# Three PSUM banks of query scores in place of two, and one bank shared by sums, turned outputs and maxima

**Trace summary.** The page is one execution under the profiler, slowest core; times in us unless marked ns, Lnnn a source line. Parts: engine busy times, 40 slices in busy tenths (PEclk is TensorE's granted clock), DMA queues, the critical chain, the costliest instruction groups (busy, mean ns, idle before and its releaser), DMA issues. The chain is left out here.

```text
span 1851.4 us, 26348 instructions
## 1 busy us (share of the span) xinstructions
PE 1491.7 (81%) x8584; PEld 832.6 (45%) x8584; DVE 970.7 (52%) x3624; ACT 734.9 (40%) x1555; POOL 481.7 (26%) x1187
## 2 busy tenths in 40 slices
PE   3887898888888898767668878988988888886775
PEld 1464465435633474323324644733465344643333
DVE  6233666464556547656314245665546484475662
ACT  1232354353444434444422323553534353344443
POOL 1011133141233213333301012243312242142332
PEclk9899898899989998788878988988998889987788
DMA  5003211312022220422010042222220223013220
GB/s 159 1 1 44 27 23 20 42 23 34 1 27 28 26 27 1 52 33 33 7 31 1 2 51 27 28 26 28 27 27 2 32 22 46 7 16 44 30 30 12
DMA packets 59160, 50.84 MB, mean 27 GB/s; under 512 B 9939, under 2 KB 56326, under 8 KB 59014
## 3 DMA queue, kind: packets, MB, share of 16 engines
q1 hardware_dynamic: 55734, 43.54, 18.7%
q10 hardware_dynamic: 3280, 5.52, 0.9%
HBM read 8.40 MB, written 2.10 MB: 6 GB/s over the span
## 5 line engine op out<-in xcount | busy, mean ns | idle before, releaser
L1050 DVE CUSTOM_DVE_ANT_0 ps<-ps,mask 128x512 f32<-128x512 f32 (+3 forms) x1024 | 484.0, 513 | 361.1 <-PE ps L1084 357.5
L838 ACT ACTIVATE prob<-ps 128x384 f32<-128x384 f32 (+1 forms) x768 | 389.9, 527 | 431.5 <-PE ps L1084 427.2
L729 POOL TENSOR_SCALAR_AFFINE_SELECT prob<-prob 128x128 f32<-128x128 f32 (+1 forms) x768 | 269.5, 356 | 818.5 <-ACT prob L838 810.5
L1084 PE MATMUL ps<-krep,qrep 96*128 96x512 bf16 (+3 forms) x1024 | 287.8, 324 | 147.2 <-DMA krep<-kpart 70.6
L1084 PE MATMUL ps<-qrep,krep 99*128 99x512 bf16 (+3 forms) x1024 | 284.5, 321 | 10.9 <-ACT prob L838 8.9
L1084 PEld LDWEIGHTS ps<-krep,qrep 96*128 96x128 bf16 x1024 | 95.2, 102 | 393.7 <-DVE qmax L1050 219.0
L1084 PE MATMUL ps<-dispt,rw_sb 128*128 128x512 f32 x448 | 205.0, 606 | 0.4
L1084 PE MATMUL ps<-prob,vaug 128*9 128x512 f32 (+3 forms) x2048 | 189.3, 469 | 0.0
L1050 DVE DVE_READ_ACCUMULATOR2_ANT qmax<- 128x1 f32 x1024 | 144.9, 142 | 0.0
L1084 PEld LDWEIGHTS ps<-dispt,rw_sb 128*128 128x128 f32 x448 | 85.1, 194 | 100.9 <-issue 96.1
L1084 PEld LDWEIGHTS ps<-qrep,krep 99*128 99x128 bf16 x1024 | 93.2, 103 | 50.4 <-ACT prob L838 30.1
(11 more groups left out here) (171 smaller groups left out, 1807.6 us busy)
## 6 DMA issues: line engine op xcount, KB each, us to landing
qrep<-qpart SPq DMA_DIRECT2D x288, 64.0 KB
krep<-kpart SPq DMA_DIRECT2D x288, 64.0 KB
ew_sb<-L_ffn_eW ACTq DMA_DIRECT2D x1, 2048.0 KB, 12.7
x<-L_attn_x SPq DMA_DIRECT2D x8, 256.0 KB, 3.6
out<-x SPq DMA_DIRECT2D x8, 256.0 KB, 5.4
rw_sb<-L_ffn_rW ACTq DMA_DIRECT2D x1, 1024.0 KB, 5.7
qrep<-mrow SPq DMA_DIRECT2D x64, 12.0 KB
rw_sb<-L_ffn_rW ACTq DMA_DIRECT2D x1, 256.0 KB, 2.8
```

The lines of the kernel that those rows point to most:

```text
L729: pool.affine_select(out=v, in_=v, compare_op=ALU.is_ge, fill=0.0, base=0, pattern=blocks_of + [[1, P]], channel_multiplier=-1).then_inc(c ...
L838: act.activation(prob[:, k % PRING, PROB_AT[b]:PROB_TO[b]], bank(B0 + score_bank(k, b), 0, width(b)), ACT.Exp).then_inc(ex, 1)
L1050: ins = dve.tensor_tensor_reduce(out=v, in0=v, in1=mask[:, T - size:T], scale=1.0, scalar=LOWEST, op0=ALU.add, op1=ALU.max, accum_out=qmax ...
L1084: return pe.matmul(o, left, right, start=start, stop=stop, skip_group_check=True)
```

**Starting point.**

| what | value |
|---|---|
| profiled execution, its own time | 1852.97 us |
| span of its trace | 1851.4 us |
| TensorE matmul (PE) busy | 1491.7 us, 81% |
| TensorE weight load (PEld) busy | 832.6 us, 45% |
| VectorE (DVE) busy | 970.7 us, 52% |
| ScalarE (ACT) busy | 734.9 us, 40% |
| GpSimd (POOL) busy | 481.7 us, 26% |
| mean granted TensorE clock | 0.895 |
| maxima, 1024 masked reductions | 484.0 us, mean 513 ns |
| reading their accumulators, 1024 | 144.9 us, mean 142 ns |

**Task.**

```python
x = x + 0.5 * ffn0(layernorm(x))          # router, top 2 of 8 experts, capacity 80
x = x + attn0(layernorm(x))               # causal softmax attention, low-rank projections
x = x + 0.5 * ffn0(layernorm(x))
x = x + 0.5 * ffn1(layernorm(x))          # token mixing, sigmoid gate, squared relu
x = x + attn1(layernorm(x))               # softmax attention, mask by chunks of 64
x = x + 0.5 * ffn1(layernorm(x))
# attention: scores = q k^T / sqrt(8); scores masked to -inf; softmax(scores) @ v; @ Wo
```

**Change tried.** Query scores get banks 0 to 2, one for each b; key scores 3 and 4, side steps 5 and 6. Bank 7 holds the weighted sums of a unit, then its turned outputs, then the turned maxima of a unit ahead. The three parts of the weighted sums are taken in the three ticks of one head instead of in one tick each of three heads; the outputs are turned in the next head. The maxima are turned, copied and sent two heads before their use instead of four. The ring of probabilities has 5 places instead of 6. The diff is whole but for one line of the setup, which clears bank 7 instead of 6.

```diff
@@ -35,7 +35,7 @@
 NPART = 3
 ROWS_S = 96
 ROWS_E = ROWS_S + NPART
-PRING = 6
+PRING = 5
 MROWS = NPART * UNIT * NT
 NEG = -1e30
 LOWEST = -3e38
...
@@ -407,10 +407,10 @@
 
         MAX_AT = UNIT - LEAD
         WEIGH_AT = UNIT
-        TAKE_AT = WEIGH_AT + NB - 1
-        TURN_AT = WEIGH_AT + NB
+        TAKE_AT = WEIGH_AT
+        TURN_AT = WEIGH_AT + 1
         NORM_AT = TURN_AT + 1
-        AHEAD = (TURN_AT - MAX_AT) // UNIT
+        ROWS_AT = MAX_AT + 2
 
         def starts(n, at):
 
...
@@ -568,7 +568,7 @@
                 elif step[0] in FILLS:
                     fills.append(step)
         nth = {step: i for i, step in enumerate(fills)}
-        A0, B0, PV, TB, S0 = 0, 2, 6, 7, 4
+        A0, B0, S0, PV = 0, NB, NB + 2, NB + 4
 
         x_in = sem_ring("x_in", GROUP)
         x_done = sem_ring("x_done", GROUP)
...
@@ -625,9 +625,9 @@
 
             return S0 + nth[step] % 2
 
-        def score_bank(k, b):
-
-            return (NB * k + b) % 2
+        def key_bank(k, b):
+
+            return B0 + (NB * k + b) % 2
 
         def width(b):
             return PROB_TO[b] - PROB_AT[b]
...
@@ -636,7 +636,7 @@
 
             return k // HALF % REP_RING, k % HALF
 
-        max_rows_ps = ps[:, TB * BANK:TB * BANK + P // 2].bitcast(BF16)
+        max_rows_ps = ps[:, PV * BANK:PV * BANK + P // 2].bitcast(BF16)
 
         with nc.Fori(0, ITERS) as it:
             def batch(t, i):
...
@@ -669,7 +669,7 @@
 
                     side = {"rep": lay_out, "store": store}
                     for n, b, steps in plan:
-                        u = starts(n, MAX_AT) if n is not None and b == 0 else None
+                        u = starts(n, ROWS_AT) if n is not None and b == 0 else None
                         if u is not None:
                             r, h = rep_of(UNIT * u)
                             sp.wait_ge(mt_sb, u + 1)
...
@@ -835,7 +835,7 @@
                         if k >= PRING:
                             act.wait_ge(pv_mm, NB * ((k - PRING) // UNIT) + b + 1)
                         act.wait_ge(sk_mm, NB * k + b + 1)
-                        act.activation(prob[:, k % PRING, PROB_AT[b]:PROB_TO[b]], bank(B0 + score_bank(k, b), 0, width(b)),
+                        act.activation(prob[:, k % PRING, PROB_AT[b]:PROB_TO[b]], bank(key_bank(k, b), 0, width(b)),
                                        ACT.Exp).then_inc(ex, 1)
 
                     def take_outputs(u):
...
@@ -867,9 +867,9 @@
                         for step in steps:
                             if step[0] in side:
                                 side[step[0]](*step[1:])
+                        if n is not None and b == 0 and (u := starts(n, ROWS_AT)) is not None:
+                            max_rows(u)
                         if n is not None and b == NB - 1:
-                            if (u := starts(n, MAX_AT)) is not None:
-                                max_rows(u)
                             if (u := starts(n, TAKE_AT)) is not None:
                                 take_outputs(u)
 
...
@@ -1046,7 +1046,7 @@
                             dve.wait_ge(max_parts, u - 1)
                         dve.wait_ge(sq_mm, NB * k + b + 1)
                         for qt, _, size, at in BANKS[b]:
-                            v = bank(A0 + score_bank(k, b), at, at + size)
+                            v = bank(A0 + b, at, at + size)
                             ins = dve.tensor_tensor_reduce(out=v, in0=v, in1=mask[:, T - size:T], scale=1.0, scalar=LOWEST,
                                                            op0=ALU.add, op1=ALU.max, accum_out=qmax[:, u % 2, j, qt:qt + 1])
                         ins.then_inc(sq_use, 1)
...
@@ -1054,7 +1054,7 @@
                     def normalize(u):
                         a, h = UNIT * u // NH, UNIT * u % NH
                         dve.wait_ge(yt_mm, u + 1)
-                        o = bank(TB).rearrange("p (t j c) -> p t j c", t=NT, j=UNIT)
+                        o = bank(PV).rearrange("p (t j c) -> p t j c", t=NT, j=UNIT)
                         link(dve.reciprocal(rden[:, u % 2, :, :], o[:, :, :, HD]))
                         if h == 0 and a > GROUP:
                             dve.wait_ge(*full("ya", a - 1))
...
@@ -1070,10 +1070,10 @@
                             "mix": mixed, "cv": mix_add, "add": add_attention, "o": add_projected}
                     for n, b, steps in plan:
                         if n is not None:
-                            if b == 0 and (u := starts(n, NORM_AT)) is not None:
-                                normalize(u)
                             if n + LEAD < HEADS:
                                 maxima(n + LEAD, b)
+                            if b == 2 and (u := starts(n, TURN_AT)) is not None:
+                                normalize(u)
                         for step in steps:
                             if step[0] in side:
                                 side[step[0]](*step[1:])
...
@@ -1240,10 +1240,10 @@
                         f = NB * k + b
                         if k % HALF == 0 and b == 0:
                             pe.wait_ge(laid[r], 16 * LAY_DMAS * (k // HALF // REP_RING + 1))
-                        if f >= 2:
-                            pe.wait_ge(sq_use, f - 1)
+                        if f >= NB:
+                            pe.wait_ge(sq_use, f - NB + 1)
                         for qt, _, size, at in BANKS[b]:
-                            ins = mm(bank(A0 + f % 2, at, at + size), qrep[0:ROWS_S, r, h, qt * P:(qt + 1) * P],
+                            ins = mm(bank(A0 + b, at, at + size), qrep[0:ROWS_S, r, h, qt * P:(qt + 1) * P],
                                      krep[0:ROWS_S, r, h, 0:size])
                         ins.then_inc(sq_mm, 1)
 
...
@@ -1256,7 +1256,7 @@
                         if f >= 2:
                             pe.wait_ge(ex, f - 1)
                         for _, kt, size, at in BANKS[b]:
-                            ins = mm(bank(B0 + f % 2, at, at + size), krep[0:ROWS_E, r, h, kt * P:(kt + 1) * P],
+                            ins = mm(bank(key_bank(k, b), at, at + size), krep[0:ROWS_E, r, h, kt * P:(kt + 1) * P],
                                      qrep[0:ROWS_E, r, h, T - size:T])
                         ins.then_inc(sk_mm, 1)
 
...
@@ -1266,8 +1266,10 @@
                         if b == 0 and u % (NH // UNIT) == 0:
                             pe.wait_ge(*took("v", a))
                         pe.wait_ge(cut, NB * (UNIT * u + UNIT - 1) + b + 1)
-                        if b == 0 and u:
-                            pe.wait_ge(pv_sb, u)
+                        if b == 0:
+                            pe.wait_ge(mt_sb, min(u + 2, UNITS))
+                            if u:
+                                pe.wait_ge(y_sb, u)
                         for _, kt, size, at in BANKS[b]:
                             at += PROB_AT[b]
                             for j in range(UNIT):
...
@@ -1277,18 +1279,15 @@
 
                     def max_rows(u):
                         pe.wait_ge(max_parts, u + 1)
-                        if u > AHEAD:
-                            pe.wait_ge(y_sb, u - AHEAD)
+                        if u >= 2:
+                            pe.wait_ge(y_sb, u - 1)
                         pe.transpose(max_rows_ps, qmp[:, u % 2, :], ident_b[:, :]).then_inc(mt_mm, 1)
 
                     def outputs(u):
                         pe.wait_ge(pv_sb, u + 1)
-                        pe.wait_ge(mt_sb, min(u + AHEAD + 1, UNITS))
-                        if u:
-                            pe.wait_ge(y_sb, u)
                         for t in range(NT):
                             of = NT - 1 - t if layer_of(UNIT * u // NH) else t
-                            ins = pe.transpose(bank(TB, t * P, (t + 1) * P), pvs[:, of * P:(of + 1) * P], ident[:, :])
+                            ins = pe.transpose(bank(PV, t * P, (t + 1) * P), pvs[:, of * P:(of + 1) * P], ident[:, :])
                         ins.then_inc(yt_mm, 1)
 
                     side = {"turn": norm_turned, "h1": router1, "h2": router2, "lg": router3, "lgt": logits, "pos": positions,
...
@@ -1304,15 +1303,12 @@
                         for step in steps:
                             if step[0] in side:
                                 side[step[0]](*step[1:])
-                        if n is not None and b == 1:
-                            for part in range(NB):
-                                if (u := starts(n, WEIGH_AT + part)) is not None:
-                                    weigh(u, part)
-                        if n is not None and b == NB - 1:
-                            if (u := starts(n, MAX_AT)) is not None:
-                                max_rows(u)
-                            if (u := starts(n, TURN_AT)) is not None:
-                                outputs(u)
+                        if n is not None and (u := starts(n, WEIGH_AT)) is not None:
+                            weigh(u, b)
```

(6 more changed lines are left out.)

**After the run.** Change in run time: +0.42%.

The change made the kernel slightly slower: 1855.65 us (median of 20 runs, 1849.34 to 1866.36) against 1850.22 us for the kernel before in the runs beside them (20 as well), ratio 1.0042 with a 95% interval of 1.0025 to 1.0059. The forecast was 1828 us.

What follows compares the result with a forecast made beforehand. TensorE, busy 81% of the span, was taken to lose time mostly to jittery waits for VectorE's maxima. 1853 - 50 (third bank) + 25 (later transfer), with 1 us lost and 1 us back, makes 1828 us, range 1792 to 1862.

Steps and rivals of the forecast that it cites:

- the weighted sums, now in one head of four, and the shared bank ... cost little: 1 us: Sums taken in one head of four, and one bank shared by users one turn apart: together 1 us lost.
- The half about the shared bank: Bank of sums, turned outputs and turned maxima: users one turn apart, so little cost, within the 1 us for both.
- The third bank: Query-score matmuls waiting for VectorE's maxima: a third fill of lead, about one turn of 0.8 us, gains 50 us.
- a real loss near 115 us: TensorE's wait for the maxima: true loss between 67.5 and 219.0 us, about half of which should go.
- Its example: A normalization of 1.20 us between two maxima on VectorE leaves TensorE idle for 1.48 us, the previous bank long filled.
- The rival that the prediction named: Lead becomes other VectorE waits (20 us gained), 14 copy-waiting places lose 3 us more each: 1875 us; no separate chance.
- The later transfer: Maxima sent two heads ahead queue behind 18 copies; TensorE stalls 5 us in four to six places, plus 25 us.
- The sum: Whole kernel: 1853 - 50 + 25, 1 us lost and 1 us back from earlier copies, makes 1828 us.

**Why the prediction was wrong.**

**What decided.** The main cause of the measured outcome is a cost that the prediction put at 1 us: the weighted sums of a unit, which the kernel before spread over three heads, are taken in the three ticks of one head. With the sums alone moved so in the kernel before, it lost 35.5 us (1887.03 against 1851.56 us, ratio 1.0206, interval 1.0179 to 1.0232). That is more than the third bank gives, 19 us: the change with two banks of query scores stood at 1.0146 of before, the change itself at 1.0042. The two sum to about 1.0% slower; the measured 0.42% leaves some 0.6% given back by the rest of the change. The cost of the sums was measured in the kernel before and not by undoing it in the change.

**The step that failed: "the weighted sums, now in one head of four, and the shared bank ... cost little: 1 us".** I counted matmuls, and their number is the same; their order was priced at next to nothing, without a reason. How it comes to cost 35.5 us is shown in part only. With the sums moved alone, the span grew by 32.1 us and TensorE's recorded busy time by 28.0 us for the same 8584 matmuls, its idle time by only 4. With the outputs turned and the side steps started two heads earlier as well, the kernel lost 41 us, and there the busy time fell by 10.1 us and the idle time grew by 47.7 us. What the two share is a lower clock. With the sums moved alone, the mean granted clock, the median over the runs, fell from 0.896 to 0.8795. That mean is between two levels, so the time at the lower one (1.2 GHz) is twice the missing share of the span: 2 x 0.104 x 1850 = 385 us before, 2 x 0.1205 x 1885 = 454 us after. Half of the 69 us more, 35 us, is what the work done in it would have saved at the higher level, and as much as the whole loss. The Trainium skill, "TensorE: Matmul & The Clock Gate", section "Terms", prices throttled time in the same way, by the share of the clock that is missing; by that rule the 69 us cost 35 us, and the 35.5 us measured in these runs agree. It is an accounting and not a proof of direction: the wait for the copies also rose, from 70.6 to 86.6 us, TensorE ran at the lower clock after stops such as one of 7.27 us, and no run held the clock fixed. Nor does it fit elsewhere as well. With the outputs turned earlier too, the clock (0.8825) accounts for 30 of 41 us; with two banks of scores in the change (0.889 against 0.897) for 18 of 28; and with only the transfer moved in the kernel before (0.900 against 0.897) it would give back 5 us where none were gained. That bunching the sums costs the time is shown; whether through the clock is argued.

**The half about the shared bank held.** That the bank of sums, outputs and maxima costs little was right in time, though the profile of the change shows 28.1 us of waiting for the normalized outputs. In the change with two banks of query scores that wait was 18.4 us. With the turned outputs given a bank of their own it was gone, yet the kernel was no faster (1.0182 against 1.0146), and the wait for the maxima of the scores rose from 81.5 to 102.9 us.

**The third bank: right in kind, mis-sized.** The prediction took about half of a real loss near 115 us, 50 us. The bank gave 19 us (1.04%, from 1.0146 with two banks of query scores in the change to 1.0042 with three). It took 97 us of idle time before weight loads and 41 us of idle array; the rest of those came back elsewhere, as the prediction said of part of them, but not of so much. Its example was also read high: where it has TensorE idle for 1.48 us, that is the weight load held back, and the array stood for 0.98 us. The rival that the prediction named had the bank at 20 us, which is what it gave, but put the loss on the copies, 42 us; the wait for them rose by 8 us in the change.

**The later transfer: seen, but its price was wrong.** The prediction put 25 us on the transfer of the maxima queueing behind 18 copies. In the change the wait was there as foreseen, 34.5 us, but moving the transfer alone in the kernel before gave a ratio of 1.0015 (0.9985 to 1.0046), at most 8.5 us. The waits for the copies and for the transfer together were 70.6 us there, just what the wait for the copies alone was before. The transfer was held by the copies in flight, for which TensorE would have waited four heads on. In the change, issuing it from ScalarE's queue left 28.9 us of the wait and slowed the kernel to 1873.89 us.

**Overlooked: the side steps.** The diff makes the outputs final two heads earlier, and the feed-forward steps are laid from there. The prediction did not see that these side steps move. Undoing that in the change cost 19 us (1875.11 us, ratio 1.0145), so the move was a gain there. Added to the sums moved in the kernel before, it lost 6 us.

**The sum.** Predicted: minus 50 for the bank, plus 25 for the transfer, 1 for the sums, 1828 us. Measured one by one: minus 19, about plus 3 with zero in its interval, plus 35. These give a kernel some 19 us slower than before. The change with the side steps put back was 27 us slower (ratio 1.0145), and the side steps take about 19 us off it. The parts were measured in different surroundings, and they do not simply add. The kernel before with sums, outputs and side steps in the same heads as in the change stood at 1.0239; the change with two banks of query scores, which adds the shared bank, the late maxima, the normalization behind the maxima of its tick and the ring of five, at 1.0146. These together gave back about 17 us, for which the prediction had 25 us of loss. So the agreement within some 8 us is partly luck.

**Open.** The change with its third bank and shared bank, but with the sums spread over three heads again, was not tried; it is what would tell whether the bank's 19 us can be had alone. The ring of five probabilities in place of six and the normalization behind the maxima of its tick were not run by themselves. Why the earlier side steps help in the change and not in the kernel before with its sums moved is not settled.

**What to carry to other kernels.**

When a change adds a buffer and pays for it by bunching other work, price the bunching first: 35.5 us for moving the same matmuls into one head of four were more than the 19 us of the buffer. A wait in the profile is not a cost until it is taken away or added by itself. Taking away a wait of 18.4 us for a shared bank did not make the kernel faster, as the engine then waited longer elsewhere; adding one of 28.3 us for a transfer cost at most 8.5 us, as the wait for the copies fell by as much. And where the place of one step is computed from a constant, look for what else is counted from it before the diff is taken at its face.

**What was not expected of the hardware.**

TensorE took 28.0 us more for the same 8584 matmuls when the weighted sums were bunched into one head of four, with its idle time almost unchanged (4 us more): the matmuls of query scores went from a mean of 324 to 332 ns and those of key scores from 321 to 330 ns, while the sums themselves went from 469 to 461 ns. The granted clock of one round fell from 0.90 to 0.87. With the side steps also started two heads earlier, the same bunching showed as 47.7 us more idle time and 10.1 us less busy time, and the sums took 498 ns. So the same reordering can show as busy time or as idle time, and neither number alone says what it cost.

After a stop of 7.27 us for copies TensorE worked on at a granted clock of 0.50, and eight of the sums took 1.90 us; at the higher level they took 1.05 us.

A transfer of 12 KB, issued 5.6 us after the last of 18 copies, held TensorE until 8.1 us after its own issue (777.25 to 785.39 us), and issuing from another engine's queue shortened the longest such wait only from 6.4 to 6.0 us.
